# Weights of the attention products read 128 columns wide instead of 96

## The diff under test

The tile of the weights becomes one flat row per set with 32 further columns at its end, set to zero with the rest. Each product reads 128 columns from its group's start on, which takes in the first 32 of the next group, and writes all 128 rows of the accumulator; rows 96 to 127 are not read. The nine probability buffers stay.

```diff
-        vbh = sb("vbh", [P, SETS, G, 96], BF16)
+        vbw = sb("vbw", [P, SETS, G * 96 + 32], BF16)
...
+        vbh = vbw[:, :, 0:G * 96].rearrange("p s (g n) -> p s g n", n=96)
...
                             pr = weights[:, at:at + cnt]
-                            lhs = values[:, f, :]
+                            lhs = values[:, 96 * f:96 * f + P]
...
-                    mm = weigh_with(vbh[:, u, :, :], (high, plo[:, ph.buffer(n), :]), sums[0:96, :], c)
+                    mm = weigh_with(vbw[:, u, :], (high, plo[:, ph.buffer(n), :]), sums[:], c)
...
-            did(dve.memset(vbh[:], 0.0), "zeros")
+            did(dve.memset(vbw[:], 0.0), "zeros")
```

## The computation

```python
smask = (i[:, None] & i[None, :]) == 0          # 1 where the positions share no bit
scores = jnp.einsum('bhqd,bhkd->bhqk', q, k) * scale
scores = scores * smask                         # masked scores are 0, not -inf
a = jax.nn.softmax(scores, axis=-1)
att = jnp.einsum('bhqk,bhkd->bhqd', a, v)
att = att.transpose(0, 2, 1, 3).reshape(Bx, Sx, Dx) @ wo + bo_
```

## Where the time went without the edit

| | before |
|---|---|
| median of 3 runs | 1636.02 us (1635.03 to 1638.57) |
| the profiled execution's own time | 1637.18 us |
| its span | 1635.4 us |
| TensorE matmul busy | 1275.5 us, 78% |
| TensorE weight load busy | 955.3 us, 58% |
| VectorE busy | 1277.1 us, 78% |
| ScalarE busy | 960.5 us, 59% |
| mean granted TensorE clock | 0.891 |

### Profiler output for the unedited kernel

How to read it: one execution, slowest core, us unless ns; L and a number is a source line. 1 busy time by engine, 2 the same in 40 slices (tenths; PEclk the granted TensorE clock), 3 DMA queues, 4 the chain that set the end, 5 groups by cost and what they waited for, 6 DMA issues and landing times.

```text
span 1635.4 us, 30836 instructions
## 1 busy us (share of the span) xinstructions
PE 1275.5 (78%) x10950; PEld 955.3 (58%) x10950; DVE 1277.1 (78%) x2498; ACT 960.5 (59%) x1739; POOL 441.1 (27%) x638
## 2 busy tenths in 40 slices
PE   3588788888788788787887878878868878787774
PEld 2256665665665665656656656656656666565554
DVE  6789769769768868868968957977976986986875
ACT  5356556657557556656756646656646665665641
POOL 6301321321312312412312322132142132132424
PEclk8579789899799899979979979989989989988886
DMA  3333303304203112221130330330430330420000
GB/s 73 91 67 91 67 1 69 67 1 90 64 6 69 35 34 57 51 52 32 38 67 20 72 69 2 68 68 1 90 69 1 69 68 1 90 63 1 2 30 26
DMA packets 62339, 78.93 MB, mean 48 GB/s; under 512 B 10248, under 2 KB 49176, under 8 KB 57308
## 3 DMA queue, kind: packets, MB, share of 16 engines
q1 hardware_dynamic: 62176, 76.79, 21.2%
HBM read 11.36 MB, written 2.10 MB: 8 GB/s over the span
## 4 chain that ended last, share of the span: by engine, by line
PE 46%; DVE 30%; issue 9%; ACT 8%; DMA 4%; SPq 1%; POOL 0%; DVEq 0%; ACTq 0%; POOLq 0%
DVE plo L1511 10%; PE sums L765 7%; DVE mx L1492 6%; PE s L872 6%; PE s L748 5%; PE s L729 5%; PE work L882 5%; DMA km<-xn 3%; ACT probs L1024 3%; PE sums L759 3%; DVE stats L1356 2%; PE work L816 2%; PE work L844 2%; PE work L639 2%; PE work L830 2%
## 5 line engine op out<-in xcount | busy, mean ns | idle before, releaser
L1024 ACT ACTIVATE probs<-s 128x512 f32<-128x512 f32 (+1 forms) x768 | 437.8, 575 | 388.2 <-PE s L748 374.2
L1511 DVE TENSOR_TENSOR plo<-probs 128x512 bf16<-128x512 f32 (+1 forms) x768 | 547.0, 728 | 114.3 <-ACT probs L1024 90.4
L1492 DVE TENSOR_REDUCE mx<-s 128x1 f32<-128x512 f32 (+3 forms) x600 | 346.7, 593 | 138.0 <-PE s L729 132.7
L748 PE MATMUL s<-qs,ks 128*128 128x128 f16 (+4 forms) x1584 | 307.0, 280 | 61.6 <-ACT probs L1024 34.0
L729 PE MATMUL s<-km,xq 68*128 68x128 f16 (+5 forms) x1584 | 231.2, 254 | 87.8 <-DVE mx L1492 69.2
L765 PE MATMUL sums<-probs,vbh 128*96 128x128 bf16 (+4 forms) x2208 | 277.8, 240 | 9.8 <-ACT probs L1024 7.1
L765 PE MATMUL sums<-plo,vbh 128*96 128x128 bf16 (+4 forms) x2208 | 269.9, 237 | 0.0
L729 PEld LDWEIGHTS s<-km,xq 68*128 68x128 f16 x1584 | 123.7, 118 | 192.9 <-DVE mx L1492 112.9
L765 PEld LDWEIGHTS sums<-probs,vbh 128*96 128x96 bf16 x2208 | 196.2, 129 | 49.3 <-issue 20.1
L748 PEld LDWEIGHTS s<-qs,ks 128*128 128x128 f16 x1584 | 130.9, 102 | 114.9 <-ACT probs L1024 59.9
L765 PEld LDWEIGHTS sums<-plo,vbh 128*96 128x96 bf16 x2208 | 187.3, 128 | 2.0
(11 more groups left out here) (146 smaller groups left out, 1879.5 us busy)
## 6 DMA issues: line engine op xcount, KB each, us to landing
ks<-hid SPq DMA_DIRECT2D x96, 256.0 KB, 4.2
xq<-hid SPq DMA_DIRECT2D x48, 256.0 KB, 4.1
ks<-k4lo SPq DMA_DIRECT2D x48, 256.0 KB, 3.8
qs<-q_hl SPq DMA_DIRECT2D x144, 64.0 KB, 2.9
km<-xn SPq DMA_DIRECT2D x24, 128.0 KB, 4.9
w_sb<-in_w SPq DMA_DIRECT2D x12, 256.0 KB, 3.6
rows_sb<-in_rows SPq DMA_DIRECT2D x6, 256.0 KB, 3.8
h<-in_x SPq DMA_DIRECT2D x2, 512.0 KB, 4.7
```

The costliest lines, as they stand in the source:

```text
L748: mm = pe.matmul(dst if f == 0 else packed(dst, f, 5), ks[:, u, f, :, :].rearrange("p i j -> p (i j)"), rhs, start=True, stop=True)
L1024: act.activation(probs[:, ph.buffer(n), 0:used], s2[:, c % 2, 0:used], ACT.Exp, scale=SCALE).then_inc(S.p_ready, 1)
L1492: ins = dve.tensor_reduce(mx[:, s, g:g + k], s1[:, c % 2, at:at + k * n].rearrange("p (k n) -> p k n", n=n), AX_X, ALU.max)
L1511: dve.tensor_tensor(plo[:, ph.buffer(n), 0:used], w, high, ALU.subtract).then_inc(S.lo_ready, 1)
```

## Measured

Faster: a run takes 0.65% less time than it did.

| | before | after |
|---|---|---|
| median | 1637.3 us (1635.03 to 1639.26, 4 runs) | 1626.88 us (1623.63 to 1628.99, 4 runs) |
| ratio after to before | | 0.9935, 95% interval 0.9911 to 0.9959 |
| the profiled execution's own time, its span | 1637.18 us, 1635.4 us | 1628.99 us, 1627.2 us |
| TensorE matmul busy | 1275.5 us | 1245.8 us |
| TensorE weight load busy | 955.3 us | 894.7 us |

The account below looks back on a forecast made before the run. No lone bound: TensorE's products alternate with VectorE's low halves (10% of the chain; products of L765 7%). A third of 16 us saved, 5, plus 1 or 2 from earlier score products, gave 1629.5 us, range 1618 to 1637.

Parts of the forecast that it names:

- Wider is not dearer: Weight loads of the probability products: 128x96 lasts 129 ns, 128x128 of f16 102 ns, so widening should not lengthen them.
- Behind products of 128 columns or more the load is hidden: In the passes over the probabilities, weight loads set the pace only behind short products, 44 ns each at 64 columns.
- Eight products of 64 columns should take 0.24 to 0.30 us instead of 0.35: Short products in the passes over the probabilities: eight fall from 0.35 us to between 0.24 and 0.30 us.
- TensorE saves 16 us, 12 to 21: Products of 64 and 32 columns over 48 sets: 12 to 21 us less TensorE work, say 16.
- A third of it lies on the path, with 1 or 2 us of other work 6.5 us in all: Products of L765 on the chain: a third of 16 us gives 5; earlier score products add 1 or 2.
- The way to a slower kernel, a lower granted clock: TensorE pauses more, another 1% of span at half clock: about 4 us beyond eating the gain, 1640 us; slower: chance 0.07.

## Looking back

### Why the prediction was right

**The main cause.** A load of 96 columns takes longer than one of the full 128, and behind products of 64 or 32 moving columns it sets the pace. With 128 columns, the products of 64 start every 29 ns instead of 45, those of 32 every 26 instead of 42. With the wide weights for these short products alone the kernel took 1626.9 us, as the whole change did (1626.88 us), against 1636.67 us before; with the wide weights for all the other products alone it took 1636.3 us. At the same granted clock this is worth an estimated 5 to 6 of the 10 us; the rest came together with a higher clock, as told below.

**Wider is not dearer: right.** The prediction read this from two rows, 129 ns for a load of 96 columns of bf16 and 102 ns for one of 128 columns of f16. After the change the load lasts 100 ns. With 127 columns it lasted 142 ns and the kernel took 1649.14 us. So the step is between 127 and 128, not a matter of the data or of the tile. The Trainium skill states a rule for this on the page "TensorE: Matmul & The Clock Gate", section "Weight-path perf modes — Fast Weight Load (FWL) and DoubleRow": the fast load is on when the number of weights is 128 and the type is not FP32. The runs at 96, 127 and 128 columns agree with it.

**Behind products of 128 columns or more the load is hidden: right.** Their starts stayed at 56 ns for 128 and 113 ns for 256 columns, and widening their loads alone gave a ratio of 1.0006 (0.999 to 1.0021).

**Eight products of 64 columns should take 0.24 to 0.30 us instead of 0.35: right, at the lower bound.** They take 0.23 to 0.24 us. The upper bound came from maxima products whose weights have 128 columns but only 68 rows, and those run slower still (33 ns for 64 columns in the trace before). The better yardstick stood in the same trace: score products of 64 columns with full weights of 128x128 started every 29 ns.

**TensorE saves 16 us, 12 to 21: sized too low.** Summed from start to start, the products of 64 and 32 columns that are followed by another took 61.7 us before and 40.6 us after, 21 us less, the upper end. The prediction took the middle of its bounds, 6 to 14 ns for a product of 64 columns, where 16 were saved, and counted every product at the full clock. At half the clock, where the trace has about a tenth of the short products, they went from 80 to 53 ns, 27 ns each instead of 16.

**A third of it lies on the path, with 1 or 2 us of other work 6.5 us in all: about right at the same clock, too low for the whole.** The median fell by 10.4 us and the profiled span by 8.2 us, half and two fifths of 21 us. The prediction's sum left the granted clock where it was, but it rose: its median is 0.891 in 17 runs of the kernel before and 0.900 in the six with wide weights for the short products alone. The time goes with it: of those 17 runs, the one at 0.900 took 1632.5 us and the two at 0.883 took 1638.59 and 1639.21 us. Among the runs at 0.897 to 0.900, the five of the kernel before have a median of 1633.1 us, and the five with wide weights for the short products alone 1627.62 us, 5.5 us less. So a little over half of the gain stands at the same clock, and the rest came with the higher one. This is an estimate from ten runs; no kernel here held the clock fixed.

The share was read from how much of the chain the products hold, and that average hides two places that behave in opposite ways. Where the maxima run, VectorE paces, and a stretch of 4.97 us stayed 4.97 us although TensorE lost 0.24 us of work in its first two passes; the saving went into waiting for the maxima. At the end of a phase sixteen short products stand ahead of the second half of the maxima's turn, and the chain that ended last runs through them: at the full clock they hold 0.57 us of it instead of 0.83. Eleven such ends, at 0.26 us each, come to an estimate of 3 us; where the rest of the gain lies was not traced. The idle time of ScalarE and VectorE at these ends fell too, from 36.7 to 26.0 us. But it does not follow the time: it is 19.7 us with the wide weights for the short products alone, at the same time as the whole change, and 33.8 us with 127 columns, in a slower kernel than before.

**The way to a slower kernel, a lower granted clock: it did not come.** The prediction feared that shorter bursts would leave TensorE more pauses and put another 1% of the span at half the clock, for 1640 us. Its sum does not reach that: 1% costs 4 us by its own numbers, which from 1629.5 us gives 1633.5. The clock went the other way, from 0.891 to 0.898 in the profiled runs. Why it rose is not shown. It is not the clock alone that makes the kernel faster: at 0.899 one run with 127 columns took 1644.75 us and one with the wide long products 1634.19 us, against 1628.99 us for the changed kernel at 0.898.

### What to carry to other kernels

When a load of weights is narrower than the array, 96 columns here, and the moving side is short, read the weights at the full 128 columns, into neighbouring data if need be, provided nobody reads the surplus rows; 127 columns are worse than 96, and only the full width pays. Look for it where products start later one after the other than products of the same size with full-width weights do: here 45 against 29 ns for 64 columns. What it brings is decided where the others wait for TensorE, not by its busy time. Compare the kernels at the same granted clock before reading a difference of half a per cent.

### What the runs showed that was not expected

- One column more or less changes the pace by a factor of two: 59 ns at 127 columns, 29 ns at 128, for products of 64 columns at the full clock. Among narrow loads the cost grows by column: 45 ns at 96 and 59 ns at 127, 0.45 ns a column; at half the clock 80 and 107 ns.
- Products of 32 columns came down to 26 ns, where 64 columns take 29 ns: halving the columns saves 3 ns. The page "TensorE: Matmul & The Clock Gate" of the Trainium skill, section "Back-to-back issue gap", gives a floor of about 25 ns from start to start; the 26 ns of this trace agree.
- Slowing cost more than speeding up brought. With 127 columns the short products' sum rose by 12.6 us (61.7 to 74.3) and those of 128 columns by 3 ns each, and the ratio of 1.008 is 13 us on 1636.67; with 128 columns the sum fell by 21 us and the time by 10 us.
- The granted clock rose clearly only where the short products became faster: it was 0.897 to 0.903 in the ten runs of the changed kernel and of the one with wide weights for the short products alone, and 0.874 to 0.900 in the 29 runs of the kernel before and of the one with wide weights for the long products alone. With 127 columns it was 0.892 to 0.899.
